# Two bias gradients taken from work that is already there, and GpSimd's running sums removed, in a fused language-model tower

**Trace summary.** How to read it: one execution, slowest core, us unless ns; L and a number is a source line. 1 busy time by engine, 2 the same in 40 slices (tenths; PEclk the granted TensorE clock), 3 DMA queues, 4 the chain that set the end, 5 groups by cost and what they waited for, 6 DMA issues and landing times. The chain is left out here.

```text
span 680.7 us, 11448 instructions
## 1 busy us (share of the span) xinstructions
PE 576.1 (85%) x2997; PEld 370.4 (54%) x2997; DVE 463.4 (68%) x1299; ACT 289.0 (42%) x694; POOL 391.9 (58%) x495
## 2 busy tenths in 40 slices
PE   5688888888888999999999977258885888887997
PEld 3366666666666776644355443134553555555776
DVE  5578888888788866172668873624784777774777
ACT  1333333333333442224654542033663666665654
POOL 5466666666667564012114676777775773773770
PEclk9799999999999999999999995587997999997999
DMA  6100000000003997011000071299999999997996
GB/s 189 31 16 16 21 19 17 16 17 16 16 17 155 421 424 314 2 66 58 1 0 32 32 310 46 81 336 404 348 340 363 328 350 314 330 348 248 314 345 210
DMA packets 69192, 117.62 MB, mean 173 GB/s; under 512 B 7952, under 2 KB 58896, under 8 KB 66320
## 3 DMA queue, kind: packets, MB, share of 16 engines
q1 hardware_dynamic: 38112, 68.19, 27.4%
q0 software_dynamic: 10752, 29.37, 12.8%
q10 hardware_dynamic: 20272, 19.41, 8.4%
HBM read 54.03 MB, written 54.53 MB: 159 GB/s over the span
## 5 line engine op out<-in xcount | busy, mean ns | idle before, releaser
L528 POOL DMA_INDIRECT sorted_z<-big,sloti x96 | 95.2, 992 | 37.0 <-issue 29.6
L1069 DVE COPY w_d<-tab 128x387 f32 x144 | 73.0, 549 | 37.5 <-issue 21.7
L1114 PE MATMUL ps<-ident,tab 128*128 128x128 f32 x384 | 58.9, 287 | 31.6 <-DVE tab L827 21.5
L561 POOL DMA_INDIRECT big<-sorted_o,sloti x64 | 60.6, 947 | 33.7 <-issue 18.9
L695 ACT ACTIVATE w_v<-ps,w_d 64x128 f32<-64x128 f32 x144 | 52.2, 362 | 61.1 <-PE ps L1356 56.2
L1114 PEld LDWEIGHTS ps<-ident,tab 128*128 128x128 f32 x384 | 44.5, 145 | 53.2 <-DVE tab L827 31.6
L1114 PE MATMUL ps<-ident,weights 128*128 128x128 f32 x288 | 50.8, 303 | 26.0 <-DMA weights<-sorted_z 26.0
L447 POOL TENSOR_TENSOR tab<-tab 128x256 f32<-128x256 f32 x32 | 23.2, 725 | 79.2 <-DVE tab L824 79.2
L1345 PE MATMUL ps<-w_d,w_v 64*128 64x256 f32 x288 | 53.1, 447 | 18.4 <-ACT w_v L695 18.3
L1145 PE MATMUL ps<-tab 128*128 128x256 f32 x256 | 65.5, 379 | 0.0
L1108 PE MATMUL ps<-weights,big 128*128 128x512 f32 x128 | 62.0, 608 | 0.5 <-ACT big L599 0.5
(11 more groups left out here) (186 smaller groups left out, 1194.6 us busy)
## 6 DMA issues: line engine op xcount, KB each, us to landing
sorted_z<-tab SPq DMA_DIRECT2D x12, 1536.0 KB, 22.3
weights<-sorted_z SPq DMA_DIRECT2D x72, 256.0 KB
sorted_o<-weights ACTq DMA_DIRECT2D x72, 256.0 KB, 4.5
tab<-big SPq DMA_DIRECT2D x32, 256.0 KB
big<-ffn_b SPq DMA_DIRECT2D x1, 4096.0 KB, 14.3
out<-tab SPq DMA_DIRECT2D x32, 128.0 KB
tab<-ffn_w SPq DMA_DIRECT2D x1, 3096.0 KB, 10.2
tab<-ffn_w2a SPq DMA_DIRECT2D x3, 1032.0 KB, 7.5
```

Source lines behind the costliest of these rows:

```text
L528: pool.indirect_dma_start(out=sorted_z[r], out_offset=bass.IndirectOffsetOnAxis(ap=sloti[:, t, r:r + 1], axis=0), in_=z2_all[:, t, :], in_ ...
L561: pool.indirect_dma_start(out=dst, out_offset=None, in_=sorted_o[r], in_offset=bass.IndirectOffsetOnAxis(ap=sloti[:, t, r:r + 1], axis=0)) ...
L1069: dve.tensor_copy(w_d[:, 2 * (s % WS) + h, :].rearrange("p (s m) -> p s m", s=3), tab3[:, :, bass.ds(s // TP * TSEG + leaf[2 * s + h] * SE ...
L1114: m = pe.transpose(dst[:, c * P:(c + 1) * P], src[:, c * step:(c + 1) * step], ident[:, :])
```

**Timings so far.**

| what | us |
|---|---|
| median of 3 runs | 683.34 (683.17 to 687.84) |
| the profiled execution's own time | 682.57 |
| its span in the profile | 680.7 |
| stage A: L795 starts in two neighbouring tiles that gather | 123.23 and 131.30 |
| the gather on GpSimd (L422) between them | 123.35 to 124.37 |
| the running sums on GpSimd (L461, L466) | 124.39 to 125.29, 125.26 to 126.16 |
| GpSimd's last operation of the derivative (L452) in that tile | 121.92 to 122.65 |
| the products with the sums (L1219), and the first of the weight updates (L845) | 281.89, 288.43 |
| a softmax's Exp with a row sum (L715), later in the kernel | 639.89 for 0.37, its READ_ACCUMULATOR at 640.16, the next ScalarE operation at 640.25 |

**Task.**

```python
h = embeddings[x]                                   # 32 x 128 tokens, D = 256
z = layernorm(h)
keys, queries, values = z @ Wk + bk, z @ Wq + bq, z @ Wv + bv
alr = 0.1 * sigmoid(z @ Wlr + blr)
def loss(ps):                                       # two layers: h = h + silu(h @ W + b)
    return sum(mean((lmm(ps, keys) - values) ** 2, -1) * alr)
g = grad(loss)((W1, b1), (W2, b2))
new = p * (1 - LR * WD) - LR * g / (sqrt(g * g) + EPS)   # for each p of W1, b1, W2, b2
h = h + lmm(new, queries)
...                                                 # tree-routed FFN and softmax attention over it
```

**Modification.** The second layer's bias gradient comes from ScalarE: its copy of the turned `da2` out of PSUM (tokens along the free axis) is split into two halves of 128 columns, each an activation with Identity and `accum_out`, so that it leaves the sum over the tile's tokens in `sums_a`; VectorE adds the 32 tiles up in the end. The first layer's is the product of the first weight gradient `g1_sb` with a column of `minus`, negated. GpSimd's two running sums go, its gather is put ahead of its power, and the waits for the sums go from VectorE and TensorE.

```diff
@@ -176,7 +176,7 @@
         d1_a, s2_a, u2_a = cut(D, 4), cut(D, 2), cut(D, 2)
         w2tmp, d2_a, dh1_a, w1tmp = cut(D, 1), cut(D, 1), cut(D, 1), cut(D, 1)
         dp_a, da2_a, da2t_a, da1_a = cut(D, 4), cut(D, 4), cut(D, 2), cut(D, 2)
-        acc_a = cut(2 * D, 1)[:, 0, :]
+        sums_a = cut(NT, DC)
         minus, crow, ck = cut(P, 1)[:, 0, :], cut(D + 1, 1)[:, 0, :], cut(2 * DC, 1)[:, 0, :]
         assert at[0] <= 48 * D
 
@@ -262,7 +262,7 @@
         u2_ready, wt2_ready, e_ready = sem("u2_ready"), sem("wt2_ready"), sem("e_ready")
         dp_ready, da2_ready, da2t_ps, da2t_ready = sem("dp_ready"), sem("da2_ready"), sem("da2t_ps"), sem("da2t_ready")
         dh1_ps, dh1_ready, da1_ready = sem("dh1_ps"), sem("dh1_ready"), sem("da1_ready")
-        sum2_done, sum1_done, grad_ps = sem("sum2_done"), sem("sum1_done"), sem("grad_ps")
+        grad_ps = sem("grad_ps")
         gsb_ready, gb_ps, gw1_ps = sem("gsb_ready"), sem("gb_ps"), sem("gw1_ps")
         chained, upd_ready = sem("chained"), sem("upd_ready")
         a1q_ps, uq_ready, h1q_ready, a2q_ps = sem("a1q_ps"), sem("uq_ready"), sem("h1q_ready"), sem("a2q_ps")
@@ -433,8 +433,7 @@
             for t in range(U):
                 gather_embedding(t)
             pool.memset(ones[:, :], 1.0).then_inc(const_ready, 1)
-            pool.memset(acc_a, 0.0).then_inc(const_ready, 1)
-            pool.wait_ge(const_ready, 4)
+            pool.wait_ge(const_ready, 3)
             for t in range(U):
                 root(t)
                 gather_embedding(U + t)
@@ -450,23 +449,13 @@
                     pool.wait_ge(wt1_ready, 2 * t + 2)
                     wait_count(pool, da1_ready, t - U + 1)
                     pool.tensor_tensor(d1_a[:, k, :], s1_a[:, k % 2, :], w1tmp[:, 0, :], ALU.add).then_inc(d1_ready, 1)
+                if t >= 0 and ok(t + 2 * U):
+                    gather_embedding(t + 2 * U)
                 if t >= 0 and ok(t + U):
                     root(t + U)
-                if t >= 0 and ok(t + 2 * U):
-                    gather_embedding(t + 2 * U)
-                if ok(t - 1):
-                    a = t - 1
-                    pool.wait_ge(da2_ready, a + 1)
-                    wait_count(pool, sum2_done, a)
-                    pool.tensor_tensor(acc_a[:, 0:D], acc_a[:, 0:D], da2_a[:, a % U, :], ALU.add).then_inc(sum2_done, 1)
-                if ok(t - 2):
-                    a = t - 2
-                    pool.wait_ge(da1_ready, a + 1)
-                    wait_count(pool, sum1_done, a)
-                    pool.tensor_tensor(acc_a[:, D:2 * D], acc_a[:, D:2 * D], da1_a[:, a % 2, :], ALU.add).then_inc(sum1_done, 1)
-
-            pool.wait_ge(const_ready, 5)
-            spelled(NT, a_body, lag=2)
+
+            pool.wait_ge(const_ready, 4)
+            spelled(NT, a_body, lag=0)
 
 
             def const(ins):
@@ -601,7 +590,9 @@
                 if ok(s):
                     act.wait_ge(da2t_ps, s + 1)
                     wait_count(act, dh1_ps, s - 1)
-                    act.copy(da2t_a[:, s % 2, :], ps_da2t).then_inc(da2t_ready, 1)
+                    for c in range(DC):
+                        act.activation(da2t_a[:, s % 2, c * P:(c + 1) * P], ps_da2t[:, c * P:(c + 1) * P], ACT.Identity,
+                                       accum_out=sums_a[:, c, s:s + 1]).then_inc(da2t_ready, 1)
                 if ok(t):
                     act.wait_ge(a2_ps, t + 1)
                     wait_count(act, da2_ready, t - 1)
@@ -806,7 +797,6 @@
                                       ALU.mult, ALU.mult).then_inc(dp_ready, 1)
                     dve.wait_ge(dp_ready, s + 1)
                     wait_count(dve, grad_ps, s - U + 1)
-                    wait_count(dve, sum2_done, s - U + 1)
                     dve.tensor_tensor(da2_a[:, s % U, :], dp_a[:, s % U, :], d2_a[:, 0, :], ALU.mult).then_inc(da2_ready, 1)
                 s = t - 2
                 if ok(s):
@@ -816,7 +806,6 @@
                     dve.wait_ge(dh1_ready, s + 1)
                     dve.wait_ge(d1_ready, s + 1)
                     wait_count(dve, grad_ps, s - 1)
-                    wait_count(dve, sum1_done, s - 1)
                     dve.tensor_tensor(da1_a[:, s % 2, :], dh1_a[:, 0, :], d1_a[:, s % U, :], ALU.mult).then_inc(da1_ready, 1)
                 if ok(t):
                     dve.wait_ge(s1_ready, t + 1)
@@ -837,8 +826,7 @@
 
 
             dve.wait_ge(grad_ps, NT)
-            dve.wait_ge(sum1_done, NT)
-            dve.wait_ge(sum2_done, NT)
+            dve.wait_ge(da2t_ready, DC * NT)
 
             def adamw(g, den, rec, w, new):
 
@@ -851,8 +839,9 @@
                                                         op0=ALU.mult, op1=ALU.add))
 
             half = "p (c n) -> p c n"
+            link(chained, dve.tensor_reduce(gb_sb[:, 0:DC], sums_a, AX.X, ALU.add))
             dve.wait_ge(gb_ps, 1)
-            link(chained, dve.tensor_copy(gb_sb, ps_misc[:, 0:4]))
+            link(chained, dve.tensor_scalar(gb_sb[:, DC:2 * DC], ps_misc[:, 0:DC], -1.0, None, ALU.mult))
             adamw(gb_sb, gbd, gbr, colsb[:, 0:4], newcols[:, 0:4])
             dve.wait_ge(gw1_ps, 1)
             adamw(ps_gw1.rearrange(half, c=DC), den_u, rec_u, w_1, w_1)
@@ -1179,7 +1168,7 @@
                 s = t - 1
                 if ok(s):
                     pe.wait_ge(da2_ready, s + 1)
-                    wait_count(pe, da2t_ready, s)
+                    wait_count(pe, da2t_ready, DC * s)
                     turn(ps_da2t, da2_a[:, s % U, :]).then_inc(da2t_ps, 1)
                 if ok(t):
                     pe.wait_ge(h1t_ready, t + 1)
@@ -1190,7 +1179,7 @@
                     m.then_inc(a2_ps, 1)
                 s = t - 1
                 if ok(s):
-                    pe.wait_ge(da2t_ready, s + 1)
+                    pe.wait_ge(da2t_ready, DC * (s + 1))
                     wait_count(pe, dh1_ready, s)
                     wait_count(pe, zt_ready, min(t + 2, NT))
                     product(ps_dh1, lambda c: da2t_a[:, s % 2, c * P:(c + 1) * P], lambda c: w_2t[:, c, :]).then_inc(dh1_ps, 1)
@@ -1204,7 +1193,7 @@
                                 lambda i: qt_all[:, i, c * CH:(c + 1) * CH])
                 m.then_inc(qt_ps, 1)
 
-            pe.wait_ge(const_ready, 4)
+            pe.wait_ge(const_ready, 3)
             pe.wait_ge(biased, 5)
             spelled(NT, a_body, lead=1, lag=1)
             pe.wait_ge(u2_ready, NT)
@@ -1212,14 +1201,12 @@
             gradient2(NT - 1)
             gradient1(NT - 1)
 
-            pe.wait_ge(sum1_done, NT)
-            pe.wait_ge(sum2_done, NT)
             pe.wait_ge(dh1_ready, NT)
-            for j in range(4):
-                m = pe.matmul(ps_misc[:, j:j + 1], acc_a[:, j * P:(j + 1) * P], ones[:, 0:1], start=True, stop=True)
-            m.then_inc(gb_ps, 1)
             queries(2)
             pe.wait_ge(gsb_ready, 1)
+            for j in range(DC):
+                m = product(ps_misc[:, j:j + 1], lambda c: g1_sb[:, c, j * P:(j + 1) * P], lambda c: minus[:, 0:1])
+            m.then_inc(gb_ps, 1)
             for m in range(DC):
                 last = product(ps_gw1[:, m * D:(m + 1) * D], lambda c: w_ak[:, c, D + m * P:D + (m + 1) * P], lambda c: g1_sb[:, c, :])
             last.then_inc(gw1_ps, 1)
```

**Predicted.** Stage A was bound by VectorE's 8.06 us loop, then by TensorE's turn, taken as 7.15 us. Winning 22 x 0.91 = 20.0 us, less 7 x 0.17 = 1.2 and 1 to 2 in reserve, gave 666 us, range 659 to 677.

**Effect.** Run time went down by 3.7%.

The changed kernel takes 659.85 us (median of 10 runs, 657.48 to 661.54) against 684.30 for the kernel before on the same chip: a ratio of 0.9634, 95% interval 0.9612 to 0.9656, or 24.5 us less. The profiled execution took 661.95 us, with a span of 660.1.

The account below looks back on a forecast made before the run.

Parts of the forecast that it names:

- VectorE's loop limits stage A, and TensorE's list is the floor under it: Stage A: VectorE's loop takes 8.06 us a tile while gathers run; shortened, it meets TensorE's own turn of 6.98 us.
- about 1.45 us of collision: Stage A's VectorE loop: time a tile that L797, L800 and L802 lose under GpSimd's gather and two sums.
- The forecast's loop of some 6.7 us: Stage A: VectorE's loop a tile without the sums and with the gather brought forward, down from 8.06 us.
- L797 is stretched by the gather, so bringing the gather forward is part of the gain: Stage A: L797 takes 1.02 us under GpSimd's gather, against 0.48 in a late tile; an earlier gather should free it.
- ScalarE's pieces make TensorE wait 0.17 us more a tile: Stage A: two copy pieces with row sums end about 0.83 us after their start, making the turn 7.15 us, not 6.98.
- The sum: Stage A total: 22 x 0.91 = 20.0 us won, less 7 x 0.17 = 1.2 us in late tiles.
- a gather that would hold up L795: Stage A: reserve of 1 to 2 us for the gather, brought forward, delaying L795 in its turn.
- The tail and the stages behind are unchanged and carry the gain: After stage A: bias update slips but stays beside the product awaited at 288.43; nothing counted, later stages should carry the gain.
- The way to the other side: Stage A: costly summed pieces and a blocking gather make 8.3 us in all 29 tiles, about 690 us; slower by over 1%: 0.04.

**Why the prediction was right in its range, and which steps missed.**

The main cause of the measured outcome is a collision between GpSimd and VectorE. GpSimd's two running sums, behind the gather in its list, fell on three VectorE products whose inputs both lie in SBUF (L797, L800 and L802), and stretched them from 0.42 to 1.02, 0.83 and 0.94 us. All three stand in the loop through VectorE and TensorE that limited stage A. So a tile took a turn of 8.06 us, from one L795 to the next; without the sums it takes 6.99 us, TensorE's own. Adds of the same shape that nobody reads, put where the sums had been, brought the old time back (686.07 us against 684.65). Moving the gather behind the sums in the kernel before, with all of its work kept, brought the whole gain (659.72 us against 684.79).

**VectorE's loop limits stage A, and TensorE's list is the floor under it: right.** The forecast read a loop of 8.06 us with about 1.45 us of collision in it, and a floor of 6.98 from the late tiles. The collision was 1.53 us: the forecast held L797 against 0.48 us in a late tile, where it was itself a little stretched, and undisturbed it takes 0.42. Of the 1.53 us, 1.07 showed; the rest lay under the floor. The forecast's loop of some 6.7 us should have been 8.06 - 1.45 = 6.61 by its own terms, and is 6.53 with the measured collision; as all of these lie under the floor, nothing came of it. From 60 to 200 us TensorE is busy for 139.50 of 140 us after the change, against 125.03 before.

**L797 is stretched by the gather, so bringing the gather forward is part of the gain: wrong.** This step was read off the overlap of two spans. Without the sums and with the gather over the whole of that product, the product took 0.42 us and the kernel 659.54; with the sums kept and the gather brought forward it took 0.99 and the kernel 684.46. None of the three products was stretched where the sums were gone. The total held only because the change took the sums out as well, and does not speak for this step; a forecast for the reordering alone would have failed, as the 671 us that was expected of it did.

**ScalarE's pieces make TensorE wait 0.17 us more a tile: wrong in size, it is zero.** The second bias gradient has ScalarE copy the turned `da2` in two pieces, each with a row sum. The estimate took 0.37 us from the start of one piece to the next, as from a softmax's Exp with its row sum to the operation behind it, and 0.83 us for both. Here the second piece started 0.26 us after the first, and the pair took 120.45 - 119.81 = 0.64 us. The weight load that needs them then began at 120.50, 0.05 us behind the second sum. With the single copy put back, and the row sums left out, the kernel took 659.21 us, the same. The charge was 29 x 0.17 = 4.9 us too much.

The Trainium skill ("ScalarE: Activation LUTs", What ACT_TABLE_LOAD costs) gives 186 ns and 0.833 ns an element for an activation with immediate scale and bias, and about 93 ns more for each pointer operand. By that, an estimate for 128 columns is 0.29 us without a bias column and 0.39 with one; the trace agrees with the 0.29 for the pieces here and has 0.37 for the Exp with its bias column.

**The sum: short by what these steps cost.** The forecast gave 20.0 - 1.2 = 18.8 us and kept 1 to 2 us back for a gather that would hold up L795; L795 took 423 to 426 ns in all 32 tiles of each of the eight kernels. Corrected, 22 turns x 1.07 and 1.0 us in the second turn (7.53 before, 6.52 after) make 24.5, against 24.7 from the first L795 to the last and 24.5 in the medians. So 666 was forecast and 659.85 measured, only 0.85 us inside the lower edge of the range of 659 to 677.

**The tail and the stages behind are unchanged and carry the gain: right.** The small bias update now ends at 266.40, 0.47 us before the first wide update at 266.87 begins.

**The way to the other side, a turn of 8.3 us by costly row sums and a blocking gather: neither part occurred.** Its time was also added up wrong: 22 x 0.24 + 7 x 1.32 = 14.5 us on top of 683.34 is about 698 us, and not 690.

On the mechanism, the traces show three things. Products with both inputs in SBUF are stretched by a wide GpSimd operation that reads SBUF (0.42 to 0.83 and more). L795, which has one input in PSUM, is not (423 to 426 ns, even under a sum). And a gather stretches neither: with the sums removed it lay over each of them, and they took 0.43 and 0.42 us. The Trainium skill ("SBUF — State Buffer", Who interferes with whom) says that a VectorE instruction with two SBUF inputs contends with a GpSimd instruction that reads SBUF, through a read interface that they share. The trace agrees with it in the first two of these.

The records also show the two engines going by turns. In the kernel before, the first sum ran from 124.39 to 125.29 and the second from 125.26 to 126.16, beside these:

```profile
123.69 1.02 DVE L797 SCALAR_TENSOR_TENSOR tab<-tab 128x256 f32<-128x256 f32 x1
...
124.75 0.83 DVE L800 TENSOR_TENSOR tab<-tab 128x256 f32<-128x256 f32 x1
...
125.50 0.94 DVE L802 TENSOR_TENSOR tab<-tab 128x256 f32<-128x256 f32 x1
```

L797 ends at 124.71, the first sum 0.58 us later, L800 0.29 us after that, the second sum 0.58 us later and L802 0.28 us after that. With the gather behind the sums it is the same: a sum ends at 126.58 and L797 0.28 us later, the next sum 0.59 us after L797, and L800 0.28 us after that sum. That each engine waits until the other has read its inputs is inferred from these steps; no run varied the sizes.

What stays open is the length of L797. Alone it would have ended at 123.69 + 0.42 = 124.11, 0.28 us before the first sum's recorded start, with only the gather over it. It is stretched only in the kernels that have the adds, so they are needed. How they reach back to it, and whether the gather or the power just ahead of them has a part in it, no run here resolved; the recorded spans of GpSimd are rough.

**What to carry to other kernels.**

Where VectorE and GpSimd work side by side, sort VectorE's operations on the limiting loop by whether both inputs lie in SBUF, and try moving GpSimd's wide reads to where VectorE waits or reads PSUM, before removing any work: here moving the gather behind the two sums was worth as much (25.1 us) as taking both sums away (24.5 us). An overlap in the timeline does not name the culprit; look for a tile or a kernel that has the one neighbour without the other. And take the floor from a stretch where the limiting engine has already changed: TensorE's 6.98 to 6.99 us in the late tiles of the kernel before was the turn after the change.

**What the runs showed of the hardware that was not expected.**

- With the sums removed, a gather's issue on GpSimd (1.02 us) over the whole of L797, a product with both inputs in SBUF, left it at 0.42 us, and L795 beside it at 0.43.
- The collision goes both ways: a GpSimd add of 128x256 took 0.72 us alone and 0.90 over a product, and in the changed kernel a one-column power took 0.79 us, where it had taken 0.56, beside products that stayed at 0.42. Of the wide pair both lost time, of the narrow one only GpSimd.
- An Identity activation of 128x128 from PSUM with a row sum took 0.29 us and its READ_ACCUMULATOR 0.21; the next began 0.26 us after the first, and the pair was done in 0.64 us against 0.39 for one plain copy of 128x256.
